# One transformer block on eight cores: two units in fp32, the weight rounding moved off GpSimd, V and the second norm's columns moved

## The edit

Five things change.

- `HALVED = K_MID`: units 2 and 3 are computed as fp32 from the weights as they landed.
- The weights of units 4 to 6 are rounded by ACT in one instruction (the place where it rounded units 2 and 3), those of V by VectorE ahead of unit 1's rows. GpSimd only subtracts, one instruction per 128 input channels. FULL of unit 4 is now made by ACT.
- In the prelude V of tile 1 moves behind the third maximum, and the fourth maximum moves ahead of the placement of the queries (`place_q`), so that unit 6 follows that placement directly. V of tiles 2 and 3 moves into step 0; tile 3 uses bank MX[2], so maximum 5 waits until V is copied.
- The second norm's columns leave step 7: the shift goes into step 15, the scale behind the last projection, and VectorE adds it inside the norm.
- 7 instead of 12 warming matmuls stand in the second norm, in another bank.

```diff
-HALVED = 2
+HALVED = K_MID
@@ attention_order
+        if s == STEPS - 1:
+            order.append(("ada", 0))
...
-              ("proj", 0), ("a_turn", 1), ("proj", 1)]
+              ("proj", 0), ("a_turn", 1), ("proj", 1), ("last_proj",), ("ada", 1)]
@@
-           *project(K_MID), ("full", K_MID), 1, ("rows", 3), *project(Q_MID), ("v", 0), ("v", 1), 1,
-           ("place", 1), ("place_q", 1), 1, *project(KQ_LAST), ("max_turn", 0), ("place_rows", 1), ("v", 2), ("v", 3))
-BESIDE = {0: (("place", 2),), 1: (("place_k", 2), ("place_rows", 2)), 2: (("place_q", 2),),
-          4: (("gate", 0),), 5: (("gate", 1),), 7: (("ada", 1),)}
+           *project(K_MID), 1, ("rows", 3), *project(Q_MID), ("v", 0), 1, ("v", 1), ("place", 1), 1, ("place_q", 1),
+           *project(KQ_LAST), ("max_turn", 0), ("place_rows", 1))
+BESIDE = {0: (("v", 2), ("v", 3), ("place", 2)), 1: (("place_k", 2), ("place_rows", 2)), 2: (("place_q", 2),),
+          4: (("gate", 0),), 5: (("gate", 1),)}
...
-WARM_INPUTS, WARM_ADA, WARM_NORM1, WARM_NORM2 = 18, 3, 4, 12
+WARM_INPUTS, WARM_ADA, WARM_NORM1, WARM_NORM2 = 18, 3, 4, 7
...
-        V_BANKS = [ST[1], O, ST[1], O]
+        V_BANKS = [ST[1], O, O, MX[2]]
@@ tensor
-                            pe.wait_ge(weights_high, 1 + (u >= K_MID))
-                            pe.wait_ge(weights_low, 1 + (u >= K_MID))
+                            pe.wait_ge(weights_high[0], 1)
+                            pe.wait_ge(weights_low, 1)
...
+                    if n == QT * PAIRS + 1:
+                        pe.wait_ge(v_copied, TT)
...
-                    pe.wait_ge(weights_high, 3)
-                    pe.wait_ge(weights_low, 3)
+                    pe.wait_ge(weights_high[1], 1)
+                    pe.wait_ge(weights_low, 2)
...
-                    pe.wait_ge(max_copied, 3)
-                    for part in range(2):
-                        mm = ada_columns(ADA2_BANK, SH_MLP, part)
-                    mm.then_inc(ada_done, 1)
+                    part = a[0]
+                    pe.wait_ge(a_ready, 1 + part)
+                    ada_columns(ADA2_BANK, SH_MLP, part).then_inc(ada_done, 1)
...
-            keep_warm(WARM_NORM2)
+            keep_warm(WARM_NORM2, MX[3])
@@ scalar
-            weights(wfirst_in, wqk[:, :, HALVED * P:K_MID * P], 0)
+            weights(wqk_in, wqk[:, :, HALVED * P:UNITS * P], 0)
...
-                    if u != K_MID:
-                        scaled(FULL, u, g_whole, b_whole, full_ready)
+                    scaled(FULL, u, g_whole, b_whole, full_ready)
@@ vector
+                    if u == 1:
+                        dve.wait_ge(wv_in, 16)
+                        dve.tensor_copy(wh[0][:, :, QKV:QKV + C], wv[:, :, :]).then_inc(weights_high[1], 1)
...
-                if stage == "full":
...
-                if stage == "ada":
+                if (stage, *a) == ("ada", 0):
                     dve.wait_ge(ada_done, 3)
-                    link(add_shift(1, ADA2_BANK[:, 0:KT]))
-                    add_scale(1, ADA2_BANK[:, KT:2 * KT])
+                    add_shift(1, ADA2_BANK[:, 0:KT]).then_inc(shift_read, 1)
...
+            def second_scale():
+
+                dve.wait_ge(ada_done, 4)
+                add_scale(1, ADA2_BANK[:, KT:2 * KT])
+
+            scales(QT, 2, second_scale)
@@ gpsimd
-                if landed is not None:
-                    pool.wait_ge(landed, 16)
-                    for k, to, c in own:
-                        ins = pool.tensor_copy(wh[0][:, k, to], src[:, k, c:c + P])
-                    ins.then_inc(weights_high, 1)
-                pool.wait_ge(weights_high, i + 1)
-                for k, to, c in own:
-                    ins = pool.tensor_tensor(wh[1][:, k, to], src[:, k, c:c + P], wh[0][:, k, to].bitcast(F32),
-                                             ALU.subtract)
+                pool.wait_ge(weights_high[i], 1)
+                n = src.shape[-1]
+                for k in range(KT):
+                    ins = pool.tensor_tensor(wh[1][:, k, first:first + n], src[:, k, :],
+                                             wh[0][:, k, first:first + n].bitcast(F32), ALU.subtract)
```

More of the change, by code:

```diff
@@ L238, in block_program @@
         cols_ready, rest_ready = sem("cols_ready"), sem("rest_ready")
-        ada_done, affine = sem("ada_done"), sem("affine")
+        ada_done, affine, shift_read = sem("ada_done"), sem("affine"), sem("shift_read")
         stats_ready, dev_ready, scales_ready = sem("stats_ready"), sem("dev_ready"), sem("scales_ready")
@@ L251, in block_program @@
         w1_split, w2_split = sem("w1_split"), sem("w2_split")
-        weights_high, weights_low = sem("weights_high"), sem("weights_low")
+        weights_high, weights_low = [sem("w_qk_high"), sem("w_v_high")], sem("weights_low")
         tokens_high, tokens_low = sem("tokens_high"), sem("tokens_low")
@@ L498, in _ @@
                     elif t == 2:
-                        pe.wait_ge(act_placed, 2)
-                    else:
                         pe.wait_ge(full_ready[KQ_LAST], 1)
                         pe.wait_ge(high_ready[KQ_LAST], 1)
+                    else:
+                        pe.wait_ge(maxed, QT * PAIRS)
                     values_of(t)
@@ L540, in _ @@
                         pe.wait_ge(dve_placed, 1)
-                        pe.wait_ge(v_copied, 3)
+                        pe.wait_ge(act_placed, 2)
                     pe.wait_ge(max_copied, g + 1)
@@ L577, in _ @@
                     elif g == 1:
-                        pe.wait_ge(affine, 2)
+                        pe.wait_ge(max_copied, 3)
                     elif g == 2:
@@ L581, in _ @@
                     else:
-                        pe.wait_ge(a_ready, 1)
+                        pe.wait_ge(shift_read, 1)
                     for t in range(QT):
@@ L602, in _ @@
                                      ident[:, :]).then_inc(a_turned, 1)
-            for t, done, value in ((0, a_last_ready, 1), (1, a_ready, KT)):
-                pe.wait_ge(done, value)
-                projection(KT - 1, t).then_inc(projected, 1)
-            keep_warm(WARM_NORM2)
+                if stage == "last_proj":
+                    for t, done, value in ((0, a_last_ready, 1), (1, a_ready, KT)):
+                        pe.wait_ge(done, value)
+                        projection(KT - 1, t).then_inc(projected, 1)
+            keep_warm(WARM_NORM2, MX[3])
             for t in range(QT):
@@ L613, in _ @@
                                  ident[:, :]).then_inc(turned2, 1)
+            pe.wait_ge(affine, 2)
             pe.wait_ge(w1_split, 1)
@@ L686, in weights @@
                 n = src.shape[-1]
-                act.activation(wh[0][:, :, first:first + n], src, ACT.Copy).then_inc(weights_high, 1)
+                act.activation(wh[0][:, :, first:first + n], src, ACT.Copy).then_inc(weights_high[0], 1)
             act.wait_ge(affine, 1)
@@ L796, in add_scale, with scales @@
                 dve.tensor_tensor(LAB[:, m], scaled_wb[:, :, :], rest[:, m], ALU.add).then_inc(affine, 1)
-            def scales(n, done):
+            def scales(n, done, meanwhile=lambda: None):
                 dve.wait_ge(stats_ready, done)
@@ L802, in scales @@
                 dve.tensor_scalar(ve_, mv[:, 0:n, 1], EPS, None, ALU.add)
+                meanwhile()
                 dve.wait_ge(dev_ready, done)
@@ L913, in _ @@
             ins.then_inc(stats_ready, 1)
-            scales(QT, 2)
+            def second_scale():
+                dve.wait_ge(ada_done, 4)
+                add_scale(1, ADA2_BANK[:, KT:2 * KT])
+            scales(QT, 2, second_scale)
             dve.wait_ge(turned, KT * TT)
@@ L999, in _ @@
                         ins.then_inc(place_ready, 1)
[L1000 to L1003, removed]
-                if landed is not None:
-                    pool.wait_ge(landed, 16)
-                    for k, to, c in own:
-                        ins = pool.tensor_copy(wh[0][:, k, to], src[:, k, c:c + P])
-                    ins.then_inc(weights_high, 1)
-                pool.wait_ge(weights_high, i + 1)
-                for k, to, c in own:
-                    ins = pool.tensor_tensor(wh[1][:, k, to], src[:, k, c:c + P], wh[0][:, k, to].bitcast(F32),
-                                             ALU.subtract)
+            for i, (src, first) in enumerate(((wqk[:, :, HALVED * P:UNITS * P], 0), (wv[:, :, :], QKV))):
+                pool.wait_ge(weights_high[i], 1)
[3 more added lines that the diff above has]
+                                             wh[0][:, k, first:first + n].bitcast(F32), ALU.subtract)
                 ins.then_inc(weights_low, 1)
```

## What the kernel has to compute

```python
ada = silu(c) @ w_ada + b_ada
sh_msa, sc_msa, g_msa, sh_mlp, sc_mlp, g_mlp = split(ada, 6)
h = ln(x, ln1_w, ln1_b) * (1 + sc_msa) + sh_msa
qkv = (h @ w_qkv + b_qkv) * gamma_qkv
attn = softmax(q @ k.T * D ** -0.5)
x = x + gamma1 * g_msa * gamma_attn_out * ((attn @ v) @ w_proj + b_proj)
h = ln(x, ln2_w, ln2_b) * (1 + sc_mlp) + sh_mlp
x = x + gamma2 * g_mlp * (gelu(h @ w_fc1 + b_fc1) @ w_fc2 + b_fc2)
```

## Baseline

| | us |
|---|---|
| median of 3 runs | 97.10 (97.06 to 102.91) |
| the profiled execution | 96.99 |
| its span, slowest core (5) | 95.3 |
| spans of the other cores | 93.8 to 95.2 |
| TensorE busy | 82.5 (87%) |
| GpSimd busy | 58.8 (62%) |
| ScalarE busy | 51.5 (54%) |
| VectorE busy | 47.3 (50%) |

### Its profile

One profiled execution on the slowest core, in us unless ns is written; L12 is line 12 of the kernel. 1 busy time (PEld: TensorE's weight loads), 2 busy tenths in 40 slices (PEclk: granted clock), 3 DMA queues, 4 the chain that ended last, 5 costly groups with the idle time before them and its releaser, 6 DMA issues.

```text
span 95.3 us, 1796 instructions; the slowest of 8 cores (93.8 to 95.3 us)
## 1 busy us (share of the span) xinstructions
PE 82.5 (87%) x620; PEld 60.6 (64%) x620; DVE 47.3 (50%) x103; ACT 51.5 (54%) x102; POOL 58.8 (62%) x131
## 2 busy tenths in 40 slices
PE   3999998837929989999978999999897997999980
PEld 3999882705917665565554694465362795999970
DVE  0448277560773809948448515471020479736420
ACT  5073667860715459486627305445966838199400
POOL 6989949999992089998499999999910000000000
PEclk9999999999999999999999955599999999999999
DMA  1789999999920022310000000000000000000003
GB/s 39 153 169 271 284 286 300 324 279 270 305 95 0 0 65 73 90 30 0 0 3 0 7 0 0 0 0 0 0 7 0 0 0 0 0 0 7 0 0 110
DMA packets 4968, 7.55 MB, mean 79 GB/s; under 512 B 608, under 2 KB 3872, under 8 KB 4960
## 3 DMA queue, kind: packets, MB, share of 16 engines
q1 hardware_dynamic: 4960, 7.44, 27.1%
HBM read 6.59 MB, written 0.26 MB: 72 GB/s over the span
## 4 chain that ended last, share of the span: by engine, by line
PE 62%; DVE 9%; POOL 8%; ACT 6%; issue 5%; DMA 5%; SPq 2%; DVEq 0%
PE O L569 8%; PE ST L551 6%; PE MX L632 6%; POOL w_low L1011 6%; PE MX L462 5%; DMA X<-in_x 5%; DVE nm L875 4%; PE W L369 4%; PE ST L554 3%; PE W L408 3%; PE W L353 3%; PE MX L621 2%; PE W L363 2%; POOL w_high L1007 2%; PE MX L358 2%
## 5 line engine op out<-in xcount | busy, mean ns | idle before, releaser
L875 DVE TENSOR_REDUCE nm<-MX 128x2 f32<-128x1024 f32 x16 | 19.4, 1222 | 13.3 <-PE MX L462 13.3
L747 ACT ACTIVATE PB<-ST 128x512 f32<-128x512 f32 x28 | 15.2, 595 | 13.4 <-PE ST L554 13.1
L369 PE MATMUL W<-ident 128*128 128x128 f32 x74 | 11.7, 327 | 1.6 <-POOL ident L958 1.6
L369 PEld LDWEIGHTS W<-ident 128*128 128x128 f32 x74 | 11.2, 240 | 1.7 <-POOL ident L958 1.6
L569 PE MATMUL O<-PB,VA 128*32 128x256 f32 x128 | 11.1, 421 | 1.0 <-ACT PB L747 0.7
L551 PE MATMUL ST<-QP,KP 64*128 64x256 f32 x56 | 10.4, 351 | 0.0
L551 PEld LDWEIGHTS ST<-QP,KP 64*128 64x128 f32 x56 | 6.9, 201 | 4.2 <-issue 3.0
L554 PE MATMUL ST<-MR,select 64*128 64x256 f32 x56 | 9.0, 297 | 0.0
L462 PE MATMUL MX<-KP,QP 64*128 64x512 f32 x32 | 7.7, 468 | 1.0 <-DVE KP L853 1.0
L554 PEld LDWEIGHTS ST<-MR,select 64*128 64x128 f32 x56 | 7.0, 206 | 0.0
L1025 POOL TENSOR_TENSOR w_low<-FULL,UH 128x512 fp32r<-128x512 f32 (+1 forms) x3 | 3.7, 1243 | 4.6 <-ACT FULL L701 4.6
(11 more groups left out here) (207 smaller groups left out, 188.7 us busy)
## 6 DMA issues: line engine op xcount, KB each, us to landing
wada<-in_w_ada SPq DMA_DIRECT2D x1, 1024.0 KB, 12.4
w<-in_w_fc SPq DMA_DIRECT2D x2, 512.0 KB, 15.1
w<-in_w_fc SPq DMA_DIRECT2D x1, 1024.0 KB, 18.2
RW<-in_rows SPq DMA_DIRECT2D x1, 896.0 KB, 14.2
X<-in_x SPq DMA_DIRECT2D x4, 128.0 KB, 2.8
wada<-in_w_ada SPq DMA_DIRECT2D x2, 256.0 KB, 5.2
wqk<-in_w_qk SPq DMA_DIRECT2D x1, 512.0 KB, 7.9
wqk<-in_w_qk SPq DMA_DIRECT2D x1, 384.0 KB, 8.3
```

Source lines behind the costliest of these rows:

```text
L369: pe.matmul(bank[:, 0:P], ident[:, :], ident[:, :], start=True, stop=True)
L747: act.activation(PB[:, s % 2, PAIRS * e:PAIRS * (e + 1), :].rearrange("p j n -> p (j n)"), score_bank(u)[:, :], ACT.Exp).then_inc(exped, 1)
L875: dve.tensor_reduce(nm[:, g % 2, t, pair:GH:PAIRS], both, AX.X, ALU.max, negate=True).then_inc(maxed, 1)
```

## Forecast, written ahead of the run

The prediction saw a prelude chain hopping between engines, then TensorE nearly throughout, with a clock fall around step 7. Terms -2.5 - 4.7 + 0.2 + 0.2 = -6.8 gave 96.99 - 6.8 + 0.11 = 90.3 us, range 88.4 to 92.4.

## On the chip

Run time went down by 4.9%.

The changed kernel takes 92.38 us, before took 97.08 on the same chip: a ratio of 0.951 with an interval from 0.946 to 0.957, so 4.9% faster. In one of the four executions of each kernel a whole die ran slower (99.21 and 102.91 us); such executions are left out of the ratios and, from the experiments on, of the times. The forecast was 90.3, the range 88.4 to 92.4. The profiled execution took 92.36 us, 1.76 of them outside the span (1.69 before).

The account below looks back on a forecast made before the run.

Parts of the forecast that it names:

- rival (3): Clock falls in a new place, behind TensorE's new idle stretches in the prelude: about 91.6 us, chance 0.15.
- rival (2): Clock falls in steps 7 to 9 all the same, giving back 2.1 us: 92.4 us, chance 0.12.
- by none on eight: In the kernel before, waits of 1.0 and 0.67 us around 27.4 us were followed by no clock fall on eight cores.
- The prelude: Everything up to step 1: step 0 starts 3.9 us sooner, net 2.5 us gained at step 1.
- the meeting: At about 22.5 us GpSimd's subtraction, first by 0.1 us, holds up VectorE's row copy of unit 3 for most of 1.29 us.
- rival (1): VectorE is first where it meets GpSimd at 22.5 us: 0.9 us less, 89.4 us, chance 0.20.
- the wait for V's copy: Step 0: maximum 5 waits for ACT's copy of V of tile 3 (0.38 us), covered by the placement; uncovered, 0.4 us.
- Steps 7 to 12: Columns leaving step 7 and full clock in steps 8 and 9: 2.62 + 2.27 - 0.2 = 4.7 us gained.
- steps 8 and 9 with the turn behind them: This stretch takes 5.57 us at 1.2 GHz and would take 3.3 us at 2.4 GHz.
- The end: Moved columns cost 0.2 us past step 15's wait and 0.2 us behind the last projection, in the norm.
- Rival (5): Clock falls behind the second eight columns and shorter warming, staying down in the last two products: 101.8 us, chance 0.03.
- (4): In the prelude VectorE loses one more turn of 1.2 us to GpSimd on the path: 91.5 us, chance 0.10.

Follow-up runs that it names:

- e3: The changed kernel with V of tiles 2 and 3 back at the end of the prelude: 90.13 us, 0.927.
- e4: The changed kernel with seven warming matmuls, whose results nobody reads, in TensorE's wait ahead of step 0: 91.06 us, 0.936.
- e7: The changed kernel with the rows of unit 3 ahead of unit 4, written before GpSimd has anything to subtract: 90.99 us, 0.938.
- e11: The changed kernel with GpSimd's subtractions of units 4 to 6 in pieces of 128 columns: 91.76 us, 0.944.
- e2: The kernel before with only the second norm's columns moved out of step 7, and 7 warming matmuls: 93.34 us, 0.960.
- e5: The changed kernel with the second norm's 16 one-column matmuls back in step 7 and 12 warming matmuls: 95.84 us, 0.986.

## Looking back

### Why the prediction was right or wrong

**The step that failed** is the weighing of rival (3), the clock falling in a new place. It got 0.15, the forecast 0.40, and it is what happened. By the prediction's own sign (the clock at 0.50 anywhere on the slowest core) the forecast was wrong: 6.8 us less were forecast, 4.7 measured. That 92.38 still lies in the range is luck. The high end, 92.4, was the price of rival (2), which did not happen, and rival (3) was priced at 91.6.

The place (the idle stretch ahead of step 0) and the cost (1 to 2 us; it was 1.8 in span) were named, but "by none on eight" was read as evidence against it. The waits then were 1.0 and 0.67 us; the new ones are 1.39 and 1.69 us. The experiments tell the two apart. With the wait of 1.4 us kept and that of 1.69 filled (e3, e4) no core fell in step 0; with the wait of 1.69 us kept and the other gone (e7) cores fell in each of four executions. The second error is in the chance. In eleven executions of the changed kernel, e7 and e11 (three, four and four), 24 of 88 cores fell, about one in four, and in each at least one. If the cores fall independently, such a chance gives 0.9 that the slowest of eight has fallen. I had weighed it as if for one core.

Worked through for core 5: 95.3, less 0.55 for an earlier start of unit 0 (12.83 against 13.38), which the change does not explain, less 6.1 for what it gained (the next paragraphs), plus 1.86 for the fall, give 90.5 of the 90.6 measured. So the steps missed by 0.7 us, and the early start hides most of that.

The 1.8 us came in two parts, by core 5 against core 1. Step 0 took 4.74 instead of 3.47 us, 1.3 more. From step 1 to the turn of the next maxima it took 5.97 instead of 5.15, 0.8 more; its step 0 had started 0.2 sooner than core 1's, which leaves 1.8 to 1.9. In the second part VectorE's maxima are late, and its small copies (L885, L886) then meet GpSimd, 0.75 and 0.64 us where core 1 has 0.17 and 0.26.

```profile
39.76 0.75 DVE L885 CAST ms<-nm 128x8 fp32r<-128x8 f32 x1
40.55 0.64 DVE L886 TENSOR_TENSOR ms<-nm,ms 128x8 fp32r<-128x8 f32 x1
```

**The prelude.** With the start of unit 0 at 12.83, the forecast times shift by 0.55. Unit 4: forecast 18.75, measured 18.72. Third maximum: 23.75, 23.79. Step 0: 30.35, 30.53. ACT's rounding 0.84, as forecast. GpSimd was first in the meeting, by 0.04 us where 0.1 was forecast, so rival (1) did not happen. On core 1 step 1 came 2.2 us sooner (36.41 before, 34.23), not 2.5. Of the difference 0.2 is the late step 0, and step 0 took 3.47 instead of 3.36 because the wait for V's copy was not wholly hidden.

**Steps 7 to 12.** Forecast 4.7, measured 4.2: from the turn of the third group's maxima to step 12 it was 13.35 us (core 5) and is 9.16. The columns' 2.62 came in full (turn to step 8: 3.99 before, 1.37 after). The term that was mis-sized is steps 8 and 9 with the turn behind them: 3.3 forecast, 3.81 measured (53.20 to 57.01), because at full clock ACT's exponentials (1.78 of 2 us busy) are close to TensorE's pace there, and single records of scores stand apart in the timeline where pairs stood before; I read that as scores waiting for ACT to empty their bank, which no run tried apart. The stretch on core 5:

```profile
54.00:56.00 2.00, 1.97 (x20) 1.23 (x18) 1.23 (x1) 1.78 (x4) 1.86 (x4) 1.00 0.00 0
```

From step 10 to step 12 it takes 0.2 longer than before (3.98 against 3.79), as forecast. The clock stayed at 1.00, so rival (2) is out; e2 and e5 show from both sides that the columns in step 7 caused the fall.

**The end.** Forecast +0.4, measured +0.26 on core 5. From the values of step 14 to those of step 15 it is 1.55 us (66.57 to 68.12), and was 1.29 (71.43 to 72.72): the eight columns cost 0.26 past the wait that they fill, 0.2 forecast. The other 0.2, in the norm, did not come: the reciprocal starts 5.35 us behind the values of step 15, and did 5.34 behind them before.

```profile
67.14 1.05 PE L355 MATMUL W<-silu,wada 128*128 128x1 f32 x8
68.12 0.64 PE L572 MATMUL O<-PB,VA 128*32 128x256 f32 x8
...
73.47 0.16 DVE L808 RECIPROCAL rs<-dev 128x2 f32<-128x2 f32 x1
```

Rival (5) did not happen, as the clock is at 1.00 to the end, and neither did (4) in the profiled execution.

### What to carry to other kernels

On eight cores a risk that hits one core in four is a cost, not a risk, if the slowest core is what counts: compare the spans core by core before looking for a slower part. When work that used to fill a wait is moved behind it, put other work there, or even matmuls that nobody reads, and look at the clock of the stretch that follows. In this kernel a GpSimd instruction held up VectorE's copies between SBUF tiles for nearly as long as it lasted (0.68 us became 1.77), so order the two, or cut the one that is met. Not all of VectorE is held up: its maxima, which read PSUM, took 1.18 us each beside GpSimd's subtraction on core 5, against 1.23 at other times.

```profile
35.48 2.82 POOL L1041 TENSOR_TENSOR w_low<-w,w_high 128x256 fp32r<-128x256 f32 x4
35.52 2.36 DVE L876 TENSOR_REDUCE nm<-MX 128x2 f32<-128x1024 f32 x2 [2.75 <-PE MX L466]
```

### What was unexpected of the hardware

The same program with the same waits fell on cores 5 and 6, then 2 and 6, then 3, 5 and 7, with the turn and step 0 2.07 us apart on core 5 and core 1 alike. What decides between them is open; no run separated it.

Sixteen one-column matmuls in a row show as 2.00 us busy of 2.00 and yet bring the clock from 2.4 to 1.2 GHz on all eight cores of both profiled executions that have them in step 7 (before and e5), with TensorE at work on both sides of them but for a wait of 0.4 us ahead of the turn. Only one core in one execution of e5 escaped. The eight in step 15 and the eight behind the projection did so on none.

A fall can cost little: in e2 three cores fell at 21 to 26 us and ended at most 0.5 us behind the mean of the others (91.0). That TensorE waits for other engines in that stretch would explain it; no run tried it apart.
